# Clock fillers on TensorE, placed differently, in a convolution attention, token attention and expert layer kernel

## The chip, the cores and the metric

The kernel runs on one core of a Trainium2 chip. The metric is the device time of one execution in microseconds; the time before is the median of three runs. A profile of one further execution tells where the time goes.

## What is computed

The input `x` is 2 images of 64 channels and 16 by 16 pixels, so 512 tokens of 64 channels. Three layers follow one another, each with a residual:

```python
# 1: attention over pixels, 4 heads of 16, on group-normed x
q, k, v = (conv1x1(group_norm(x), w, b) for w, b in qkv)
x = x + conv1x1(softmax(q.T @ k / 4) @ v.T, pw, pb)
# 2: token attention, on layer-normed tokens t (B = 2, N = 256, C = 64)
n = layernorm(t)
attn = softmax((n @ Wq.T) @ (n @ Wk.T).T)
attn = attn / (1e-6 + attn.sum(axis=1, keepdims=True))
bn = batchnorm((n - attn.T @ n) @ Wt.T + bt)
t = t + n + relu(bn)
# 3: mixture of 8 experts, one expert per token, capacity 80
h = layernorm(t)
logits = h @ gate_w + gate_b
idx = argmax(softmax(logits)); pos = running count of idx
buf[idx, pos] = h                      # dispatch
y = relu(buf @ w1 + b1) @ w2 + b2      # two layers per expert
t = t + y[idx, pos] * prob             # combine
```

The result is written back as images of channels.

## The kernel before, in words

Everything fits on the chip at once. The 512 tokens are 4 chunks of 128, two per image; a function with the argument `b` does one image, one with `ch` one chunk, one with `gr` four of the eight experts. Five programs, one per engine (`block.sync`, `block.gpsimd`, `block.tensor`, `block.scalar`, `block.vector`), run side by side. Each is a straight list of calls written out by hand, and an engine executes its list in that order. Between engines only semaphores order the work: `then_inc` at the end of an instruction, `wait_ge` ahead of one. A semaphore's name tells what it announces (`xs1_ok`, `oh_ok`).

In TensorE's list, `keep_warm(n, k)` (L402) issues `n` matmuls of a 128 by 128 tile of ones against 512 columns of ones, in bf16, into PSUM bank `k`. Nothing reads the result. These are the clock fillers. They wait for nothing, so TensorE executes them as soon as it has come to them, and what stands behind them in the list comes after them. How many stand at each place is in two tuples, `W` and `WF` (L208, L209).

The steps that the change touches, in the order of TensorE's list, with what they wait for:

- `residual(1)` (L549) adds the input of image 1 to the bank that holds the pixel attention's output. `layer1_proj(0)` (L571) then projects image 0's tokens for the token attention; it waits for `xs1_ok`, which VectorE sets when the low half of those tokens is written (L1142).
- `out_proj(1)` and `out_proj_T(1)` (L555, L561) finish image 1's pixel attention. `layer1_qkT(0)` (L581) transposes the queries and keys of image 0 once VectorE has written their low halves (L1159); ScalarE copies them out (L901). One filler, `layer1_proj(1)`, two fillers, and `energy(0)` (L589), which waits for ScalarE's copy. Then three fillers, `layer1_qkT(1)`, four fillers, `energy(1)`.
- `offsets` (L629) multiplies the attention weights; VectorE and ScalarE finish the layer, three fillers and the bias rows of the experts lie beside that (L622, L662, with one and eight rows of the array in use).
- `t1_T(b)` (L637) transposes the new tokens, ScalarE copies them out (L916), and `gate(b)` (L645) multiplies them with the gate's weights. Between the transposes and the gate matmuls of each image stand the fillers `W[13]` and `W[15]`.
- Two bias steps follow `gate(1)`, then the fillers `W[16]`, then `counts()` (L603, L605), which counts the tokens of each expert. It waits for `oh_ok`: VectorE's routing (L1222 to L1232), a chain of six small operations on the logits that ends with the one-hot matrix.
- Behind the counts one filler stands (`W[21]`), and VectorE works out the slots (L1242, L1247) and the dispatch matrices (L1253), which `dispatched` (L677) waits for. The expert layers (L691, L702), the combination (L718) and the way back to images (L806, L811) follow.

Of the kernel before, what the change touches and what calls it, by code (L numbers as in the profile page):

```python
# [51 lines left out]
def build(nc, x, gn_w, gn_b, qw, qb, kw, kb, vw, vb, pw, pb, a_wq, a_wk, a_wv, a_bv, a_wt, a_bt,  # L52
          a_gamma, a_beta, a_mean, a_var, gate_w, gate_b, w1, b1, w2, b2, out):
    ctx = ExitStack()
    with ctx:
# [149 lines left out]
        s = {n: sem(n) for n in names}  # L205

        IDENT16_OK, TRI_OK, SLOTNO_OK, SLOTID_OK, IDBASE_OK, PREFER_OK = range(1, 7)
        W = (8, 3, 2, 0, 0, 0, 2, 1, 3, 4, 2, 3, 0, 2, 0, 2, 5, 0, 0, 0, 0, 1, 0)  # L208
        WF = (0, 0, 1, 2, 0)  # L209
        block = ctx.enter_context(nc.Block())  # L210

        def twice(ap, shape):
# [183 lines left out]
        def _(pe):  # L396
            mm = nc.tensor.matmul

            def keep_warm(n, k):

                for _k in range(n):
                    mm(bank[k][:, :], ones_bf[:, :], ones_bf[:, :].unsqueeze(1).to_broadcast([P, 4, P]), start=True, stop=True,  # L402
                       skip_group_check=True)

            pe.wait_ge(s["c_warm"], 1)
            keep_warm(W[0], 3)

# [7 lines left out]

            keep_warm(W[1], 3)
            pe.wait_ge(s["d_vecg"], 32)
            nc.tensor.transpose(bank[6][:, 0:2], vecg[:, :], ident[0:2, 0:2]).then_inc(s["vecg_T"], 1)
            pe.wait_ge(s["d_wvp"], 16)
            nc.tensor.transpose(bank[1][:, 0:C], wvp_n[0:C, :], ident[0:C, 0:C]).then_inc(s["wvp_T"], 1)  # L420
            keep_warm(W[2], 3)
            pe.wait_ge(s["d_vec"], 32)
            nc.tensor.transpose(bank[2][:, 0:2], vecs[:, :], ident[0:2, 0:2]).then_inc(s["vec_T"], 1)
            keep_warm(W[3], 3)

# [41 lines left out]
            def maxima(b):  # L467

                pe.wait_ge(s["s_max"], HP * b + 2)
                for c in range(CPB):  # L470
                    last = mm(bank[QSB[b]][:, c * P:(c + 1) * P], nz[:, b, c, :], ident[:, :], start=False, stop=True,
                              skip_group_check=True)
                last.then_inc(s["qs_ps"], 1)

            def scores_T(b):

                pe.wait_ge(s["qs_ok"], b + 1)
                for hp in range(HP):
                    for m in range(CPB):
                        for h in (2 * hp, 2 * hp + 1):  # L480
                            last = mm(bank[SB[b] + h][:, m * NTOK:(m + 1) * NTOK], qk[head(h), b, 1, m * P:(m + 1) * P],  # L481
                                      qs[head(h), b, :], start=True, stop=True)
                    last.then_inc(s["sT_ps"], 1)
# [21 lines left out]
            def sums_spread(b):  # L505

                pe.wait_ge(s["rinv_ok"], b + 1)
                for c in range(CPB):
                    for h in range(HEADS):
                        g = c * HEADS + h  # L510
                        last = mm(bank[TRB[b]][head(h), NTOK + c * P:NTOK + (c + 1) * P], rinv[:, b, g:g + 1].to_broadcast([P, HR]),
                                  ident[:, :], start=True, stop=True)
                last.then_inc(s["rb_ps"], 1)
# [29 lines left out]
            def residual(b):  # L543

                pe.wait_ge(s[("e_ok", "ot_ok")[b]], (HP + 1, 1)[b])
                pe.wait_ge(s["c_table"], IDENT16_OK)
                for k in range(2):
                    for c in range(CPB):
                        mm(bank[TB[b]][:, c * C:(c + 1) * C], xr[:, k, c * P:(c + 1) * P], ident16[:, rows(b)],  # L549
                           start=(k == 0 and c == 0), stop=False, skip_group_check=True)  # L550

            def out_proj(b):
                pe.wait_ge(s["ot_ok"], b + 1)
                for c in range(CPB):
                    last = mm(bank[TB[b]][:, c * C:(c + 1) * C], ot[:, b, c * P:(c + 1) * P], pwt[:, 0:C],  # L555
                              start=False, stop=True, skip_group_check=True)
                last.then_inc(s["t0_ok"], 1)
# [6 lines left out]
            def layer1_proj(b):  # L564

                pe.wait_ge(s["w1_ok"], 1)
                pe.wait_ge(s["bn_Bs"], 1)
                pe.wait_ge(s["xs1_ok"], b + 1)
                for c in range(CPB):
                    for k in range(2):  # L570
                        last = mm(bank[XB[b]][:, c * OW:(c + 1) * OW], xs1[:, b * NTOK + c * P:b * NTOK + (c + 1) * P],  # L571
                                  w16[:, k, :], start=(k == 0), stop=(k == 1))
                last.then_inc(s["p1_ps"], 1)

            def layer1_qkT(b):
                pe.wait_ge(s["c_table"], IDENT16_OK)
                pe.wait_ge(s["qk1_lo"], CPB * (b + 1))
                xt = bank[XB[b]][0:C, ST1].bitcast(F16)
                for q in range(2):
                    for c in range(CPB):  # L580
                        last = nc.tensor.transpose(xt[:, q * NTOK + c * P:q * NTOK + (c + 1) * P],  # L581
                                                   qkt[:, b * CPB + c, q * C:(q + 1) * C], ident16[:, :])
                last.then_inc(s["qk1_T"], 1)

            def energy(b):

                pe.wait_ge(s["qk1_ok"], b + 1)
                for c in range(CPB):
                    mm(bank[EB[b][c]][:, 0:NTOK], qk1[:, b, 0, c * P:(c + 1) * P], qk1[:, b, 1, :],  # L589
                       start=True, stop=True).then_inc(s["en_ps"], 1)  # L590
# [144 lines left out]
            maxima(1)  # L735
            keep_warm(WF[2], 6)
            scores_T(1)
# [10 lines left out]
            out_proj_T(0)  # L748
            sums_spread(1)
            residual(1)  # L750
            layer1_proj(0)
            out_proj(1)
            out_proj_T(1)
            layer1_qkT(0)
            keep_warm(W[7], 3)
            layer1_proj(1)
            keep_warm(W[6], 3)
            energy(0)
# [657 lines left out]
```

## Time and profile before

| | |
|---|---|
| median of 3 runs | 60.75 us (60.68 to 60.85) |
| profiled execution | 60.63 us, of which 58.7 us from the first to the last instruction |
| TensorE, matmuls | 49.9 us busy (85%), 457 instructions |
| VectorE / ScalarE / GpSimd | 35.8 / 25.9 / 21.5 us busy |
| mean granted TensorE clock | 0.942 of full speed |
| fillers (L402) | 39 matmuls, 14.6 us busy |
| chain of waits that ended last | TensorE 62%, VectorE 16%, "issue" 7% |

The span is what the profile covers; the execution's own time is 1.9 us longer. TensorE's clock has two levels, 2.4 GHz (granted share 1.0) and 1.2 GHz (0.5). Busy time of TensorE is modelled from the start of a matmul to the end of its last result, and consecutive matmuls overlap, so the distance between the starts of two matmuls tells better what one costs its successor. In the timeline, rows of one line that follow each other are merged ("x4"), and what stands in brackets is the idle time of that engine before the row and what ended it.

### The profile page before, as it was taken

The page shows a single profiled execution, that of the slowest core. Times are in us where ns is not written, and L with a number is a line of the kernel's source. Part 1 is how long each engine was busy: PE and PEld are TensorE (multiplying, and loading weights), DVE is VectorE, ACT ScalarE, POOL GpSimd, SP SyncE. Part 2 cuts the span into 40 slices and gives each one's busy share as a digit, 9 for nine tenths or more (in the row PEclk, how much of TensorE's full clock was granted, in tenths as well). Part 3 has the DMA queues.
Part 4 walks back from the last instruction along what each step waited for, and adds up shares of the span by engine and source line. Part 5 has one row for each costly group of instructions (what it writes and reads, how often), then busy time and mean ns, then how long its engine had stood idle before and what let it go on. Part 6 is the DMA issues. An engine that isn't in the chain of part 4 may idle for free.

```text
span 58.7 us, 1325 instructions
## 1 busy us (share of the span) xinstructions
PE 49.9 (85%) x457; PEld 30.5 (52%) x457; DVE 35.8 (61%) x147; ACT 25.9 (44%) x65; POOL 21.5 (37%) x47
## 2 busy tenths in 40 slices
PE   2999789889979999918699999998998799999900
PEld 0434356665546575615332379563432579899500
DVE  3962523959841524687657098993743959987700
ACT  0019550341687949305350789535910392224020
POOL 5922105373893055970711000595000049900000
PEclk9999999999999999999656999999855999999999
DMA  0310011379999000000000000000000000000011
GB/s 0 112 38 9 1 13 22 44 212 208 213 196 240 2 0 0 0 0 0 17 0 0 0 0 6 0 0 0 0 0 0 0 0 11 0 0 11 0 48 47
DMA packets 3911, 2.13 MB, mean 36 GB/s; under 512 B 1591, under 2 KB 3903, under 8 KB 3904
## 3 DMA queue, kind: packets, MB, share of 16 engines
q1 hardware_dynamic: 3608, 1.97, 16.6%
q10 hardware_dynamic: 296, 0.07, 0.5%
q8 instruction: 4, 0.07, 0.5%
q14 instruction: 3, 0.02, 0.2%
HBM read 1.90 MB, written 0.13 MB: 35 GB/s over the span
## 4 chain that ended last, share of the span: by engine, by line
PE 62%; DVE 16%; issue 7%; ACTq 6%; ACT 4%; DVEq 0%
PE pair L402 13%; PE pair L481 4%; PE pair L457 4%; PE pair L494 4%; PE pair L718 3%; ACTq L823 3%; PE pair L629 3%; PE pair L677 3%; DVE hid L1276 3%; ACTq L821 2%; PE pair L662 2%; DVE nz L1067 2%; PE pair L622 2%; PE pair L811 2%; DVE lve L1121 2%
## 5 line engine op out<-in xcount | busy, mean ns | idle before, releaser
L402 PE MATMUL pair<-ones_bf 128*128 128x512 bf16 x39 | 14.6, 494 | 1.1 <-DVE ones_bf L1014 1.1
L370 POOL TENSOR_TENSOR w<-w,w 128x512 f16<-128x512 f32 x4 | 4.6, 1160 | 10.0 <-ACT w L955 10.0
L402 PEld LDWEIGHTS pair<-ones_bf 128*128 128x128 bf16 x39 | 3.8, 118 | 5.8 <-issue 3.9
L377 POOL TENSOR_SCALAR comb<-slotrow,slotid 80x512 f16<-80x512 f16 x2 | 3.4, 1717 | 7.4 <-ACT slotrow L933 7.4
L1067 DVE TENSOR_REDUCE nz<-pair 128x4 f32<-128x1024 f32 x4 | 4.8, 1223 | 1.6 <-PE pair L457 1.6
L858 ACT ACTIVATE e<-pair 128x1024 f32<-128x1024 f32 x4 | 3.9, 1021 | 0.9 <-PE pair L481 0.9
L347 POOL TENSOR_TENSOR lrs<-lve,mhalf 128x2 f32<-128x2 f32 x4 | 2.8, 711 | 2.1 <-DVE lve L1121 1.9
L825 ACT ACT_TABLE_LOAD x1 | 1.3, 1283 | 4.2 <-issue 4.2
L1264 DVE TENSOR_SCALAR comb<-slotrow,slotid 80x512 f16<-80x512 f16 x6 | 2.5, 443 | 0.7 <-ACT slotrow L933 0.7
L1163 DVE TENSOR_REDUCE nmax<-pair 128x1 f32<-128x256 f32 x4 | 1.6, 414 | 1.9 <-PE pair L589 1.9
L457 PE MATMUL pair<-qk 32*128 32x256 f32 x32 | 2.3, 397 | 0.5 <-ACT lw L867 0.5
L481 PE MATMUL pair<-qs,qk 32*128 32x256 f32 x32 | 2.3, 400 | 0.4 <-DVE qs L1072 0.4
L702 PE MATMUL pair<-w,hid 128*80 128x64 f32 x32 | 2.6, 236 | 0.0
L955 ACT ACTIVATE w<-w 128x512 f16<-128x512 f32 x4 | 2.6, 664 | 0.0
L702 PEld LDWEIGHTS pair<-w,hid 128*80 128x80 f32 x32 | 2.5, 152 | 0.1
L901 ACT ACTIVATE qk<-pair 64x512 f16<-64x512 f16 x2 | 1.2, 592 | 2.8 <-PE pair L581 2.8
L896 ACT ACTIVATE qkt<-p1s 128x128 f16<-128x128 f32 x4 | 1.1, 310 | 3.0 <-DVE p1s L1150 3.0
L677 PE MATMUL pair<-disp,x2t 128*128 128x320 f16 x8 | 1.7, 297 | 0.6 <-DVE disp L1253 0.6
L494 PE MATMUL pair<-e,vone 128*32 128x256 f32 x32 | 2.1, 384 | 0.0
L1150 DVE TENSOR_SCALAR p1s<-pair,lrs 128x96 f32<-128x96 f32 x4 | 1.1, 312 | 1.7 <-PE pair L571 1.7
L718 PE MATMUL pair<-y,comb 80*128 80x64 f16 x64 | 2.1, 193 | 0.1
L481 PEld LDWEIGHTS pair<-qs,qk 32*128 32x128 f32 x32 | 1.5, 184 | 1.1 <-DVE qs L1072 0.7
(214 smaller groups left out, 112.7 us busy)
## 6 DMA issues: line engine op xcount, KB each, us to landing
w<-in_L_ffn_w_dram SPq DMA_DIRECT2D x3, 512.0 KB, 6.9
xa<-in_x_dram SPq DMA_DIRECT2D x1, 128.0 KB, 2.1
out_dram<-osb SPq DMA_DIRECT2D x2, 64.0 KB, 2.2
wqk_n<-in_L_conv_qw_dram ACTq DMA_DIRECT2D x1, 32.0 KB, 2.3
wqk_n<-in_L_conv_kw_dram ACTq DMA_DIRECT2D x1, 32.0 KB, 2.3
wvp_n<-in_L_conv_vw_dram SPq DMA_DIRECT2D x1, 32.0 KB, 2.2
wp_n<-in_L_conv_pw_dram SPq DMA_DIRECT2D x2, 16.0 KB, 2.1
w1a_n<-in_L_attn_Wt_dram SPq DMA_DIRECT2D x1, 32.0 KB, 2.3
```

The source lines that it names most:

```text
L347: g.tensor_tensor(lrs[:, k, chs(b)], lve[:, k, chs(b)], mhalf[:, :], ALU.pow).then_inc(s[rs], 1)
L370: g.tensor_tensor(w1_16[:, 1, z, :, :], w1_32[:, :].rearrange("d (e p h) -> d e h p", e=NE, h=FH)[:, z, :, :], w1_16[:, 0, z, :, :], ALU.s ...
L377: g.tensor_scalar(comb[:, e, :], slotrow[:, :], slotid[:, e:e + 1], None, ALU.is_equal).then_inc(s["comb_ok2"], 1)
L402: mm(bank[k][:, :], ones_bf[:, :], ones_bf[:, :].unsqueeze(1).to_broadcast([P, 4, P]), start=True, stop=True, skip_group_check=True)
L457: last = mm(bank[SB[b] + h][:, c * NTOK:(c + 1) * NTOK], qk[head(h), b, 0, c * P:(c + 1) * P], qk[head(h), b, 1, :], start=True, stop=True)
L481: last = mm(bank[SB[b] + h][:, m * NTOK:(m + 1) * NTOK], qk[head(h), b, 1, m * P:(m + 1) * P], qs[head(h), b, :], start=True, stop=True)
L494: last = mm(bank[PVB[b]][head(h), 0:NTOK], vone[:, m, b, h, :], e32[:, b, h, m, :], start=(m == 0), stop=(m == 1))
L677: last = mm(bank[DB[gr]][:, 0:SG], x2t[:, ch, :], disp[:, ch, gr * SG:(gr + 1) * SG], start=(ch == 0), stop=(ch == NCH - 1))
L702: last = mm(YB[gr][0:CAP, e * C:(e + 1) * C], hid[:, gr, h, o:o + CAP], w2_32[:, e, h, :], start=False, stop=(h == FH - 1), skip_group_che ...
L718: last = mm(bank[DB[b]][:, c * C:(c + 1) * C], comb[:, e, (b * CPB + c) * P:(b * CPB + c + 1) * P], y16[:, k, e * C:(e + 1) * C], start=(g ...
L858: a.activation(e32[:, b, hp * 2:(hp + 1) * 2, :, :].rearrange("p h m n -> p h (m n)"), pair[SB[b] // 2 + hp][:, :, :], ACT.Exp, scale=QSCA ...
L1067: v.tensor_reduce(out, pair[SB[b] // 2 + hp][:, :, :].rearrange("p h (c n) -> p h c n", c=CPB), AX, ALU.max, negate=True).then_inc(s["s_ma ...
```

## The change

Three counts in the tuples differ, and one call is new. `W[13]` goes from 2 to 3 (ahead of `gate(0)`), `W[15]` from 2 to 4 (ahead of `gate(1)`), `W[16]` from 5 to 2 (ahead of `counts()`), and `WF[1]` from 0 to 4, used by a new call between `residual(1)` and `layer1_proj(0)`. The new fillers write the same bank 3 as their neighbours. In sum there are 43 fillers in place of 39.

```diff
-        W = (8, 3, 2, 0, 0, 0, 2, 1, 3, 4, 2, 3, 0, 2, 0, 2, 5, 0, 0, 0, 0, 1, 0)
-        WF = (0, 0, 1, 2, 0)
+        W = (8, 3, 2, 0, 0, 0, 2, 1, 3, 4, 2, 3, 0, 3, 0, 4, 2, 0, 0, 0, 0, 1, 0)
+        WF = (0, 4, 1, 2, 0)
...
             sums_spread(1)
             residual(1)
+            keep_warm(WF[1], 3)
             layer1_proj(0)
             out_proj(1)
```

## Rows read from the trace of the kernel before

**Rows 1.** The page: granted clock in 40 slices, and the fillers' group.

```profile
PEclk9999999999999999999656999999855999999999
...
L402 PE MATMUL pair<-ones_bf 128*128 128x512 bf16 x39 | 14.6, 494 | 1.1 <-DVE ones_bf L1014 1.1
```

**Rows 2.** Stretches: busy us of each engine (instructions), granted clock, DMA share.

```profile
25.00:28.25 3.25, 1.43 (x14) 0.93 (x11) 2.60 (x14) 0.91 (x3) 1.25 (x3) 1.00 0.01 3
28.50:31.50 3.00, 3.00 (x14) 1.15 (x15) 1.88 (x8) 1.13 (x3) 1.19 (x3) 0.50 0.02 5
34.60:38.00 3.40, 3.40 (x24) 2.61 (x24) 3.07 (x18) 2.75 (x10) 0.64 (x1) 1.00 0.01 2
38.60:41.90 3.30, 3.03 (x23) 1.71 (x22) 2.13 (x15) 2.17 (x7) 1.74 (x3) 1.00 0.00 0
42.00:45.00 3.00, 3.00 (x12) 0.96 (x10) 1.21 (x8) 0.77 (x3) 0.00 (x0) 0.50 0.00 0
45.50:55.50 10.00, 9.57 (x156) 8.22 (x156) 8.44 (x33) 3.80 (x10) 3.42 (x2) 1.00 0.01 3
```

**Rows 3.** Timeline around the projection: start, us, engine, line, operation, idle before.

```profile
24.86 0.29 PE L549 MATMUL pair<-ident,xr 128*128 128x64 f16 x4
...
25.75 0.43 DVE L1142 TENSOR_TENSOR xs<-pair,xs 64x256 f16<-64x256 f32 x1
...
26.33 0.33 PE L571 MATMUL pair<-w,xs 128*128 128x96 f16 x4 [1.18 <-DVE xs L1142]
```

**Rows 4.** Timeline of the token attention, from projection to second energies.

```profile
26.77 0.54 DVE L1150 TENSOR_SCALAR p1s<-pair,lrs 128x96 f32<-128x96 f32 x2 [0.59 <-PE pair L571]
...
28.41 0.61 PE L581 MATMUL pair<-ident,qkt 128*64 128x128 f16 x4 [0.80 <-DVE qkt L1159]
28.44 0.43 DVE L1142 TENSOR_TENSOR xs<-pair,xs 64x256 f16<-64x256 f32 x1
...
29.05 0.59 ACT L901 ACTIVATE qk<-pair 64x512 f16<-64x512 f16 x1 [1.02 <-PE pair L581]
...
29.67 1.05 PE L402 MATMUL pair<-ones_bf 128*128 128x512 bf16 x2
29.98 0.54 DVE L1150 TENSOR_SCALAR p1s<-pair,lrs 128x96 f32<-128x96 f32 x2 [1.11 <-PE pair L571]
...
30.66 0.60 PE L589 MATMUL pair<-qk 64*128 64x256 f16 x2
30.68 0.60 DVE L1159 TENSOR_TENSOR qkt<-p1s,qkt 128x64 f16<-128x64 f32 x2
...
32.20 0.41 PE L581 MATMUL pair<-ident,qkt 128*64 128x128 f16 x4
...
32.65 0.59 ACT L901 ACTIVATE qk<-pair 64x512 f16<-64x512 f16 x1 [1.78 <-PE pair L581]
...
33.52 0.39 PE L589 MATMUL pair<-qk 64*128 64x256 f16 x2
```

**Rows 5.** Timeline from the gate's transposes to the slots.

```profile
39.24 0.59 PE L402 MATMUL pair<-ones_bf 128*128 128x512 bf16 x2
...
39.97 0.24 PE L645 MATMUL pair<-g,t1T 128*128 128x8 f16 x4
...
40.18 0.59 PE L402 MATMUL pair<-ones_bf 128*128 128x512 bf16 x2
...
40.91 0.24 PE L645 MATMUL pair<-g,t1T 128*128 128x8 f16 x4
...
42.45 2.31 PE L402 MATMUL pair<-ones_bf 128*128 128x512 bf16 x5
42.58 0.19 DVE L1232 TENSOR_TENSOR onehot<-cand,cmax 128x32 bf16<-128x32 f32 x1
...
44.56 0.23 PE L603 MATMUL pair<-onehot,tri 128*128 128x32 bf16 x1
...
44.96 0.19 DVE L1242 TENSOR_TENSOR sprod<-pair,onehot 128x32 f32<-128x32 f32 x1 [1.72 <-PE pair L605]
```

## The prediction

> **What bounds the kernel now.** I read the page first. TensorE is busy 85% of the span, and the chain of waits that ended last lies on it for 62%. Then the clock: in the 40 slices of 1.47 us the digits fall twice, to 6 5 6 and to 8 5 5 [rows 1], and everywhere else they are full. The table of stretches says what TensorE was doing [rows 2]. It had matmuls in 1.43 of 3.25 us before the first fall, and from 28.50 to 31.50 the granted share is 0.50, the lower level of 1.2 GHz. Before the second fall, from 38.60 to 41.90, it was busy 3.03 of 3.30 us, and yet the share is 0.50 again from 42.00 to 45.00. In both slow stretches TensorE is busy all the time (3.00 of 3.00), VectorE and ScalarE are not: there TensorE is the bound. From 45.50 on it is busy 9.57 of 10 us at the full 2.4 GHz.
>
> Last the timeline, for what TensorE does while slow. Much of it is fillers, which nobody needs. Five of them run from 42.45, and the counts behind them start at 44.56 [rows 5]: a filler costs its successor (44.56 - 42.45) / 5 = 0.42 us at 1.2 GHz, so 0.21 at 2.4 GHz. The counts' own input, the one-hot matrix, was written by 42.58 + 0.19 = 42.77. So the kernel waits 1.8 us there for fillers. Likewise the first energies start at 30.66, behind two slow fillers that began at 29.67, though ScalarE had their input copied by 29.05 + 0.59 = 29.64 [rows 4].
>
> **Part 1, four fillers ahead of the projection.** They start when `residual(1)` is through, at about 25.0 (its row starts at 24.86 with four small matmuls), and take 4 x 0.21 = 0.84 us: till 25.9. The projection cannot start before VectorE's write ends at 25.75 + 0.43 = 26.18; it started at 26.33 after 1.18 us of idle TensorE, so a semaphore costs 0.15 [rows 3]. So the fillers lie wholly in that idle time and cost nothing. If the cover were gone, because the clock were already low, they would end at 25.0 + 4 x 0.42 = 26.7 and the projection would be 0.35 late. Queued behind them is only TensorE's own list; who waits for the projection is VectorE's scaling at 26.77.
>
> What they bring is the clock, and this the rows of before can't show; I bound it. From below: nothing, the clock falls at 28.4 as before. From above: it stays at 2.4 GHz. The nearest rows are the stretch from 34.60 to 38.00, in which TensorE worked all of 3.40 us, and after which it kept the full clock, and the stretch from 25.00 to 28.25, which lost it with 1.43 us of work. With the fillers the latter has some 2.3. They are matmuls of the full array, as the fillers in the stretches that kept the clock are. I take the upper value.
>
> Then the token attention at full speed, step by step [rows 4]:
> - `layer1_qkT(0)` starts at 28.41 as before, as it waits for VectorE. ScalarE's copy started 29.05 - 28.41 = 0.64 after it when slow; for image 1, at full clock, 32.65 - 32.20 = 0.45. So the copy runs from 28.86 to 29.45.
> - `layer1_proj(1)` waits for VectorE's write, 28.44 + 0.43 = 28.87, and 0.15: it starts at 29.02. VectorE scales its result 26.77 - 26.33 = 0.44 later (image 0 [rows 3, 4]): 29.46, where it was 29.98. The low halves follow at the same distance, 30.68 - 29.98 = 0.70, with 0.60 of their own: done at 30.76.
> - The two fillers behind the projection end at about 29.6, where the first energies start, in place of 30.66. Three more fillers then end at 30.5.
> - `layer1_qkT(1)` waits for the low halves: 30.76 + 0.15 = 30.91, where it was 32.20. **Saved: 1.29.**
>
> What is late next is VectorE's and ScalarE's chain through the low halves, not TensorE, so more clock would bring nothing here. Behind 32.20 the trace of before is at full clock: the second energies at 33.52 and what follows keep their distances, and come 1.29 earlier.
>
> **Part 2, three more at the gates.** The gate matmuls of image 0 start at 39.97 for their input; two fillers started at 39.24 [rows 5]. A third starts 2 x 0.21 later, at 39.67, and is through by 39.88: free. For image 1 fillers start at 40.18; four take 0.86, till 41.04, and the gate matmuls started at 40.91. So `gate(1)` is 0.13 late, I take 0.14. The bounds are 0 and 0.43 (two whole fillers). The routing waits for it, and so the one-hot matrix comes at 42.77 + 0.14 = 42.91.
>
> **Part 3, three fewer ahead of the counts**, with the clock kept at 42.0. The two bias steps took TensorE from 40.91 to 42.45; 0.14 later, and two fillers at 0.21, it is free at 43.0. The counts then wait for the one-hot matrix and 0.15: 43.06, where they were 44.56. **Saved: 1.50.** They need 44.96 - 44.56 = 0.40 to release VectorE when slow; I take 0.05 off for the clock (bounds 0 and 0.20). What is late next is VectorE, which stood idle for 1.72 us ahead of the product that uses the counts: the 1.55 fit into that, and not much more would. If the clock still falls there, the two fillers end at 42.45 + 0.14 + 2 x 0.42 = 43.43 and 1.13 is saved.
>
> Why I take it that the gate fillers hold the clock: ahead of the second fall TensorE was idle for only 0.27 of 3.30 us [rows 2], but what it did there, beside four fillers, were bias steps on one and eight rows of the array and small transposes and gate matmuls. From 34.60 to 38.00 it was busy with five fillers and the full-array products of the offsets, and kept its clock. The change makes the one stretch more like the other; this likeness is all that the rows give. The Trainium skill ("TensorE: Matmul & The Clock Gate", "Why this matters for your kernels") has it that idle gaps between bursts of matmuls drop the clock. The trace agrees at the first fall and not at the second, where there was hardly a gap; by that rule fillers in a busy stretch would do nothing for the clock, and the time that of the first rival below.
>
> **The sum.** 1.29 + 1.50 + 0.05 = 2.84, all on the chain, since everything behind the counts waits for them and the rest from 45.50 runs at full clock already. GpSimd and the DMA engines have nothing to do from 42.00 to 45.00 (0.00 and 0.00 [rows 2]), so neither holds the dispatch back. Against the profiled execution's own 60.63 us (span 58.7 and 1.9 around it) this makes 57.79. The median before is 0.12 above that execution, so I say 57.9.
>
> **The rivals.**
> - *The second fall stays*: the gate fillers go into a stretch that had hardly a gap, and change nothing for the clock. For it: 3.03 of 3.30 busy and it fell. Against it: 3.40 of 3.40 before 38.00 and it didn't. It saves 1.29 + 1.13 = 2.42, and as the dispatch now comes earlier it lies partly in the slow stretch: a stretch of before lost at most 1.2 to 1.3 slices [rows 1], 1.8 to 1.9 us, of which I put 0.7 on the dispatch. 60.75 - 1.7 = **59.0**.
> - *The first fall stays*: the four fillers don't hold the clock. For it: TensorE still idles for the 0.80 us ahead of 28.41 [rows 4], right where the clock falls. It saves part 3 alone: 60.75 - 1.55 = **59.2**.
> - *The falls come at other places in each execution*, so that a place for fillers helps only in some. Then the times of one kernel would spread by what a fall costs; they lie within 0.17 us, with the profiled one 0.05 below. Only the removed fillers would pay, 1.1 us: **59.6**. The Trainium skill (same page, "Part 1: The HAM clock gate") calls the moment at which the clock rises "run-variable". No two traces here can be compared yet; the three times speak against it.
> - *Nothing is gained*: the chain through VectorE and ScalarE is as long as TensorE's, and the fillers only filled it. Against it: the counts started 1.8 us after their input. **60.7.**
> - *Slower*: the three fillers taken out ahead of the counts were what kept the clock for the dispatch and the experts. TensorE then idles while VectorE makes the slots, and the clock falls there and stays low over the small matmuls of the experts and the combination, the stretch from 45.50 of which 9.57 of 10 us are busy [rows 2]. Fully slow until the combination ends it would cost up to the 7.6 us that it takes; weight loads bound part of it (8.22 of 10), so I take half, 3.8: 60.75 - 2.84 + 3.8 = **61.7**. It decides from 2.84 on. Against it: the stretch from 42.00 to 45.00 held those fillers at the low clock, and the clock rose with them only at the end; and the stretch itself is dense work.
>
> **How the numbers follow.** The forecast of 57.9 has 0.60, the second fall staying 0.13, the first fall staying 0.09, wandering falls 0.06, nothing 0.04, slower 0.08. Faster by over 0.3%, about what a measurement of this kernel can tell from no change, is 0.60 + 0.13 + 0.09 + 0.06 = 0.88; within 0.3% 0.04; slower 0.08. The forecast's own range is 57.5 (bounds of parts 2 and 3) to 58.3. The range to 59.3 takes in the next two rivals and leaves 0.18 out.
>
> **What would show each step.** In the changed kernel's profile: no digit below 9 in the clock's slices between the start and the end; the four new fillers between the small residual matmuls and the projection, which still starts at 26.3; `layer1_qkT(1)` at 30.9; `gate(0)` unmoved against its transposes, `gate(1)` 0.14 later against its own; the counts no longer behind fillers but 0.15 behind the one-hot matrix, at about 41.8; the dispatch at about 43.0. I am wrong if a stretch of 0.5 remains, or if a new one lies in the dispatch or the experts.

## The result, and the profile after

The changed kernel takes 58.86 us in the median of four executions (58.04 to 60.47), the kernel before 60.80 (60.68 to 62.41) beside it. The ratio is 0.960 (95% interval 0.947 to 0.973), which leaves out executions that the measurement counts as disturbed. So it is 1.9 us faster where I had forecast 2.9, inside the range, and its executions lie 2.4 us apart.

The profiled execution has a span of 57.3 us against 58.7. Its own time is 60.47 us: 3.2 us lie around the span, where the others of that measurement have 1.9. I compare spans, therefore. From the page of the changed kernel, the granted clock in 40 slices and the fillers:

```profile
span 57.3 us, 1333 instructions
...
PEclk9999999999999999999999999999996569999999
...
L402 PE MATMUL pair<-ones_bf 128*128 128x512 bf16 x43 | 13.9, 438 | 1.1 <-DVE ones_bf L1015 1.1
```

The two dips of before [rows 1] are gone, and a new one stands in slices 31 to 33. A filler's record lasts 438 ns in the mean in place of 494. The stretches, with the same columns as [rows 2]:

```profile
25.50:28.85 3.35, 2.28 (x18) 1.18 (x15) 2.70 (x14) 0.91 (x3) 1.35 (x3) 1.00 0.03 7
29.00:39.90 10.90, 10.86 (x72) 6.37 (x72) 8.24 (x43) 6.75 (x21) 4.17 (x7) 1.00 0.00 1
40.00:43.30 3.30, 2.62 (x17) 1.16 (x15) 2.48 (x15) 2.23 (x7) 0.00 (x0) 1.00 0.00 0
43.45:46.60 3.15, 3.15 (x22) 2.25 (x23) 1.69 (x8) 1.43 (x4) 0.77 (x1) 0.50 0.00 0
47.60:54.00 6.40, 6.40 (x114) 5.87 (x112) 5.48 (x23) 1.62 (x5) 1.50 (x1) 1.00 0.01 3
```

From 29.00 to 39.90, where the token attention lies, TensorE has its full clock (1.00). From 43.45 to 46.60, which is the dispatch and the first expert layer, it has 0.50. Just ahead of that, from 40.00 to 43.30, TensorE was busy 2.62 of 3.30 us. Ahead of the transposes, from 25.50 to 28.85, it was busy 2.28 of 3.35 us with the new fillers, where before had 1.43 of 3.25 [rows 2].

The timeline that answers to [rows 3, 4]:

```profile
25.48 1.03 PE L402 MATMUL pair<-ones_bf 128*128 128x512 bf16 x4
26.82 0.33 PE L571 MATMUL pair<-w,xs 128*128 128x96 f16 x4 [0.32 <-DVE xs L1143]
...
28.90 0.38 PE L581 MATMUL pair<-ident,qkt 128*64 128x128 f16 x4 [0.80 <-DVE qkt L1160]
...
31.39 0.38 PE L581 MATMUL pair<-ident,qkt 128*64 128x128 f16 x4
```

The four fillers stand at 25.48, and 0.32 us of idle time are still left between them and the projection. From the first transposes at 28.90 to the second at 31.39 it is 2.49 us; before, 28.41 to 32.20 was 3.79. And what answers to [rows 5]:

```profile
38.39 0.81 PE L402 MATMUL pair<-ones_bf 128*128 128x512 bf16 x3
...
39.12 0.24 PE L645 MATMUL pair<-g,t1T 128*128 128x8 f16 x4
...
40.19 0.24 PE L645 MATMUL pair<-g,t1T 128*128 128x8 f16 x4
...
41.54 0.60 PE L402 MATMUL pair<-ones_bf 128*128 128x512 bf16 x2
...
41.87 0.19 DVE L1233 TENSOR_TENSOR onehot<-cand,cmax 128x32 bf16<-128x32 f32 x1
...
42.20 0.18 PE L603 MATMUL pair<-onehot,tri 128*128 128x32 bf16 x1
...
42.55 0.19 DVE L1243 TENSOR_TENSOR sprod<-pair,onehot 128x32 f32<-128x32 f32 x1
...
43.45 1.23 PE L677 MATMUL pair<-disp,x2t 128*128 128x320 f16 x4 [0.77 <-DVE disp L1254]
```

The counts at 42.20 now start 0.14 us behind the end of the one-hot matrix (41.87 + 0.19), not behind fillers. From the first gate at 39.12 to the counts it is 3.08 us; before it was 44.56 - 39.97 = 4.59. The combination and the last transposes, from the same view:

```profile
49.89 2.03 PE L718 MATMUL pair<-y,comb 80*128 80x64 f16 x64
...
52.92 1.18 PE L812 MATMUL pair<-ident,yt 128*64 128x128 f32 x8
```

Two things eat into this gain. The dispatch to the start of the combination takes 49.89 - 43.45 = 6.44 us, at the low clock in its first part. And the whole program is later from its first microseconds on. The two timelines, the kernel before and then the changed one, at the start, where not an instruction differs (of before, the last transposes too):

```profile
4.73 0.81 PE L402 MATMUL pair<-ones_bf 128*128 128x512 bf16 x3
...
7.14 1.14 PE L431 MATMUL pair<-xn,wqk 64*128 64x256 f32 x8 [0.41 <-DVE xn L1054]
...
54.52 1.18 PE L811 MATMUL pair<-ident,yt 128*64 128x128 f32 x8
```

```profile
5.00 1.20 PE L402 MATMUL pair<-ones_bf 128*128 128x512 bf16 x3
...
7.63 1.13 PE L431 MATMUL pair<-xn,wqk 64*128 64x256 f32 x8 [0.40 <-DVE xn L1055]
```

Three fillers last 0.81 us in the one and 1.20 in the other, and the first projection of the pixels starts at 7.14 and at 7.63. In the changed kernel's execution TensorE's clock rose later: the first entry in the trace's record of the clock stands at 5.82 us, in that of before at 4.44. (The page's digits are 9 ahead of that entry too, where nothing is recorded; the changed kernel's first eight fillers start between 1.1 and 4.1 us, some 0.43 apart, which is the spacing at the low clock.) So 0.49 us were gone before any changed instruction ran.

### The profile page after: what moved, and what is told of

The parts are those of the page before. It is cut to its first block, busy times and chain, and to the rows that moved or that the text cites. A ratio compares the mean times of both kernels' runs of the same rounds, so it can differ in the third digit from the quotient of the medians.

```text
span 57.3 us, 1333 instructions
## 1 busy us (share of the span) xinstructions
PE 49.3 (86%) x461; PEld 31.2 (54%) x461; DVE 35.2 (61%) x147; ACT 26.2 (46%) x65; POOL 21.4 (37%) x47
## 4 chain that ended last, share of the span: by engine, by line
PE 72%; DVE 16%; issue 3%; ACT 3%; DVEq 0%
PE pair L402 17%; PE pair L702 4%; PE pair L677 4%; PE pair L481 4%; PE pair L457 4%; PE pair L494 4%; PE pair L718 3%; PE pair L629 3%; PE pair L691 3%; DVE nz L1068 2%; PE pair L812 2%; DVE lve L1122 2%; PE pair L807 2%; PE pair L502 1%; PE pair L595 1%
## 5 line engine op out<-in xcount | busy, mean ns | idle before, releaser
L402 PE MATMUL pair<-ones_bf 128*128 128x512 bf16 x43 | 13.9, 438 | 1.1 <-DVE ones_bf L1015 1.1
L677 PE MATMUL pair<-disp,x2t 128*128 128x320 f16 x8 | 2.5, 468 | 0.8 <-DVE disp L1254 0.8
L1265 DVE TENSOR_SCALAR comb<-slotrow,slotid 80x512 f16<-80x512 f16 x6 | 2.0, 351 | 1.0 <-ACT slotrow L934 1.0
L1277 DVE TENSOR_SCALAR hid<-pair,b1col 128x80 f32<-128x80 f32 x8 | 1.8, 288 | 0.9 <-PE pair L691 0.9
L629 PEld LDWEIGHTS pair<-us,e 128*128 128x128 f32 x16 | 1.9, 192 | 0.1
```

What stands on the lines that cost most here:

```text
L629: last = mm(bank[XB[b]][:, m * (C + 1):(m + 1) * (C + 1)], e1[:, b, c, m * P:(m + 1) * P], us[:, b * CPB + c, :], start=False, stop=(c == ...
L677: last = mm(bank[DB[gr]][:, 0:SG], x2t[:, ch, :], disp[:, ch, gr * SG:(gr + 1) * SG], start=(ch == 0), stop=(ch == NCH - 1))
```

## The experiments

The theory after this result: the moment at which the chip raises or lowers the clock lies at another place of the program in every execution, so that a thin stretch of TensorE's work is hit in some executions and not in others; the change covers the stretch ahead of the projection and leaves the one between the gates and the dispatch thin. The rivals: the removed fillers alone paid; or their removal is what makes the dispatch slow.

What tells this apart is the granted clock of each execution, which every timed execution lists with its span. All of them, with those of the kernel before that ran beside:

| kernel | executions | at 0.99 of the clock or more | their spans, us | the others: clock | spans, us | median time, us |
|---|---|---|---|---|---|---|
| before (with e1 to e10) | 25 | 4 | 56.6 to 57.1 | 0.879 to 0.943 | 58.8 to 61.1 | 60.9, 61.1 and 60.8 |
| the change (six first runs, e7) | 12 | 5 | 56.1 to 56.5 | 0.940 to 0.970 | 57.0 to 58.7 | 58.9, 59.0 |
| e1, projection alone | 5 | 3 | 56.6 to 56.8 | 0.905, 0.933 | 59.1, 59.5 | 58.7 |
| e5, counts alone | 4 | 0 | | 0.912 to 0.970 | 57.2 to 58.3 | 59.6 |
| e2, gates and counts | 4 | 0 | | 0.915 to 0.970 | 57.2 to 60.0 | 60.1 |
| e3, no gate fillers | 4 | 0 | | 0.960 to 0.969 | 56.4 to 57.0 | 59.2 |
| e4, more behind the counts | 4 | 4 | 55.9 to 56.8 | | | 58.4 |
| e8, the same, not at the gates | 6 | 6 | 55.9 to 56.6 | | | 58.5 |
| e6, none ahead of the counts | 4 | 0 | | 0.941 to 0.971 | 57.1 to 57.9 | 59.8 |
| e10, behind the counts only | 4 | 0 | | 0.937 to 0.970 | 57.1 to 58.2 | 59.9 |
| e9, none from the projection on | 4 | 0 | | 0.822 to 0.849 | 59.5 to 60.3 | 61.8 |

The kernel before, too, has executions at full clock, at 58.5 to 59.0 us, which the three times that I had did not show. Against those the change is worth some 0.5 us of span (56.6 to 57.1 against 56.1 to 56.5). The rest of its gain is that fewer executions have slow stretches, and shorter ones. Of the 0.5, an estimate gives 0.26 to the fillers taken out ahead of the counts: in before the second gate stands 0.94 behind the first, the bias steps take 1.35 at full clock (40.19 to 41.54), and five fillers 5 x 0.21 = 1.05, 3.34 in sum where the change has 3.08. e1, which keeps the five, has spans of 56.6 to 56.8 at full clock, like the kernel before. What the rest is stays open; the start alone moves by that much between the two profiles shown above (7.14 and 7.63).

The experiments ran in three sessions, each on another chip, and the kernel before was at full clock in 2 of 7, 0 of 11 and 2 of 7 executions; so shares are best compared within a session. In the first, e1 has 3 of 5, e4 4 of 4, e3 and e5 0 of 4. In the second, the change has 3 of 6, e8 6 of 6, e6 and e9 0 of 4. In the third, e2 and e10 have 0 of 4, and the change did not run beside them.

That the moment differs, and where the fall then comes, the profiles show. The clock's first rise lies between 3.9 us (e9) and 7.0 us (e6) of the span. In the five profiles where one fall comes around the counts or the dispatch 37.5 us behind that rise (before, the change, e3, e5, e6), it moves along with the rise: from 41.7 us (e3, rise at 4.13) to 44.5 us (e6, rise at 6.99).

**e7, the change again**, with no edit.

> The changed kernel once more, unaltered, for how its executions spread. Theory (the moment at which the chip decides on the clock lies differently against the kernel in each execution, and the change covers the stretch ahead of the projection but not the one around the counts): some executions at full clock throughout, near 58.1 us, the others with one slow stretch in or ahead of the dispatch, 58.9 to 59.7 us; none with two. Before: executions at full clock near 58.5 to 59.0 us and, more of them, 60.7 to 61.6 us with two slow stretches. Rival (the first runs were chance, the change only moved the mean): a spread as wide as before's, up to 61 us.

Measured: 58.96 us (58.19 to 60.62), three of six executions at full clock, one at 0.970, two at 0.940 and 0.942. So theory in kind, but not "none with two": the last two lost twice as much clock as one stretch costs (which stretches, their clock alone does not tell). Its profile fell on an execution without a slow stretch, and so shows what the prediction had been worked out for. The clock's slices, and the timeline:

```profile
PEclk9999999999999999999999999999999999999999
```

```profile
7.34 1.14 PE L431 MATMUL pair<-xn,wqk 64*128 64x256 f32 x8 [0.40 <-DVE xn L1055]
...
28.61 0.38 PE L581 MATMUL pair<-ident,qkt 128*64 128x128 f16 x4 [0.80 <-DVE qkt L1160]
...
31.09 0.38 PE L581 MATMUL pair<-ident,qkt 128*64 128x128 f16 x4
...
38.83 0.24 PE L645 MATMUL pair<-g,t1T 128*128 128x8 f16 x4
...
41.92 0.18 PE L603 MATMUL pair<-onehot,tri 128*128 128x32 bf16 x1
...
43.17 0.93 PE L677 MATMUL pair<-disp,x2t 128*128 128x320 f16 x4 [0.77 <-DVE disp L1254]
...
48.77 2.05 PE L718 MATMUL pair<-y,comb 80*128 80x64 f16 x64
...
51.83 1.18 PE L812 MATMUL pair<-ident,yt 128*64 128x128 f32 x8
```

First to second transposes 2.48 us, first gate to counts 3.09, dispatch to combination 5.60. The slow execution above has 2.49, 3.08 and 6.44: the low clock in the dispatch costs 0.84 us. The last transposes start 54.52 - 51.83 = 2.69 us earlier than before's, though the start is 0.20 later (7.34 against 7.14).

**e1, the projection's fillers alone:**

```diff
-W[13], W[15], W[16] = 3, 4, 2
+W[13], W[15], W[16] = 2, 2, 5
```

> Part 1 alone: four fillers ahead of the projection, the gates and the counts as before (2, 2 and 5 fillers). Theory (each part pays by itself, by the clock): the fall at 28.4 is gone and the first energies and second transposes come 1.29 us earlier against the projection; the five fillers ahead of the counts stay, slow or fast depending on where the clock falls now: 59.0 to 59.6 us. Rival (only the removed fillers paid, the clock's falls are where chance puts them): no change, 60.7 us, and a slow stretch of about 3 us near the projection in its trace.

Measured: 58.70 us (58.48 to 61.36). Neither the theory nor the rival: three executions at full clock, near 58.6 us, and two at 61.1 and 61.4. Clock and timeline of one of the latter:

```profile
PEclk9999999999999999999999999998555589999996
```

```profile
29.20 0.38 PE L581 MATMUL pair<-ident,qkt 128*64 128x128 f16 x4 [0.80 <-DVE qkt L1160]
...
31.68 0.38 PE L581 MATMUL pair<-ident,qkt 128*64 128x128 f16 x4
...
42.37 2.31 PE L402 MATMUL pair<-ones_bf 128*128 128x512 bf16 x5
44.47 0.23 PE L603 MATMUL pair<-onehot,tri 128*128 128x32 bf16 x1
```

The saving at the token attention is there (29.20 to 31.68, 2.48 us). But the clock fell behind it, and then the five fillers ahead of the counts run slow again, 42.37 to 44.47, as before.

**e5, fewer fillers ahead of the counts alone:**

```diff
-W[13], W[15], WF[1] = 3, 4, 4
+W[13], W[15], WF[1] = 2, 2, 0
```

> Part 3 alone: two fillers ahead of the counts in place of five, nothing else changed. Theory: the fall at the token attention stays, the counts start 1.1 us (slow clock) to 1.5 us (full clock) earlier: 59.2 to 59.7 us. Rival (the three removed fillers were what kept the clock for the dispatch): a slow stretch in the dispatch and the expert layers takes the gain back, 60.7 us or more.

Measured: 59.57 us (59.07 to 60.25), the theory's time, but not by its way. Clock and timeline:

```profile
PEclk9999999999999999999999999999995579999998
```

```profile
28.89 0.38 PE L581 MATMUL pair<-ident,qkt 128*64 128x128 f16 x4 [0.80 <-DVE qkt L1160]
...
31.38 0.38 PE L581 MATMUL pair<-ident,qkt 128*64 128x128 f16 x4
...
43.32 1.22 PE L677 MATMUL pair<-disp,x2t 128*128 128x320 f16 x4 [0.77 <-DVE disp L1254]
...
49.79 2.03 PE L718 MATMUL pair<-y,comb 80*128 80x64 f16 x64
```

Here the token attention ran at full clock without any filler ahead of the projection (28.89 to 31.38, 2.49 us); in this execution the fall came elsewhere, in the dispatch, 43.32 to 49.79, 6.47 us. The rival has a point, the dispatch is slow; but that costs 0.87 against the 5.60 of e7, and does not take the gain of the counts back. None of its four executions is at full clock, though.

**e2, the gates and the counts without the projection's fillers:**

```diff
-WF = (0, 4, 1, 2, 0)
+WF = (0, 0, 1, 2, 0)
```

> The change without its four fillers ahead of the projection. Theory (those fillers remove the slow stretch of the token attention, which comes in most executions of the kernel before and costs 1.3 us): in some executions a slow stretch between the projection and the offsets again, so spread from 58.1 to 60.5 us with a median about 0.5 to 1 us above the changed kernel's 58.9. Rival (the moment decides alone and the fillers there do nothing): the same spread as the changed kernel, median 58.9.

Measured: 60.09 us (59.15 to 62.45), no execution at full clock, and one us above the changed kernel: what the theory expects, but four executions do not settle it, and the change did not run beside them. In its profile the slow stretch is at the token attention, and longer than before's:

```profile
PEclk9999999999999999999555569999999999999999
```

```profile
28.43 0.61 PE L581 MATMUL pair<-ident,qkt 128*64 128x128 f16 x4 [0.80 <-DVE qkt L1160]
...
32.61 0.64 PE L581 MATMUL pair<-ident,qkt 128*64 128x128 f16 x4
```

The transposes are 4.18 us apart. Of the four profiles without fillers ahead of the projection (before, e2, e5, e9) two have a slow stretch there, and in e9 it begins right behind, at 31.2 us; of the eight with them, none. Those that start alike tell most. In before and e2 the clock first rises at 4.44 and 4.09 us and falls 23.9 us later; e3 and e4, which have the fillers, rise at 4.13 and 4.68 and keep the clock through that moment. But e9, without them and with its rise at 3.90, kept it there too. So that the fillers hold the clock here is likely, not shown.

**e3, the change without the gate fillers:**

```diff
-W[13], W[15] = 3, 4
+W[13], W[15] = 2, 2
```

> The change without its three fillers around the gates (2 and 2, as before); four ahead of the projection and two ahead of the counts as in the change. Theory of the prediction (the gate fillers hold the clock through the counts): the clock falls around the counts or the dispatch in all executions, 0.4 to 1.0 us slower than the changed kernel's median of 58.9. Rival (they only delay the gate by 0.14 and the clock does not ask for them): 58.7 us, and the same share of disturbed executions as the changed kernel.

Measured: 59.15 us (58.49 to 59.89), no execution at full clock (0.960 to 0.969). In its profile the clock falls at 41.7 us, at the counts:

```profile
PEclk9999999999999999999999999999975599999996
```

By the median it is 0.2 to 0.3 us above the changed kernel, less than the theory's least, and its spans (56.4 to 57.0) are not longer than the changed kernel's (56.1 to 58.7). So neither the theory nor the rival is borne out. Four executions do not settle the share at full clock either: with that of the changed kernel, 5 of 12, four misses in a row would come up one time in nine. The same holds of e2.

**e4, three fillers ahead of the counts and four behind:**

```diff
-W[16], W[21] = 2, 1
+W[16], W[21] = 3, 4
```

> The change with three fillers ahead of the counts and four behind them, in the idle time of TensorE ahead of the dispatch (0.77 us in the changed kernel's trace). Theory (the slow stretch in the dispatch comes from the little work that TensorE does between the gates and the dispatch, and it comes or not as the moment of the decision lies differently in each execution): no slow stretch in the dispatch, all executions near the fastest of the changed kernel, 58.0 to 58.4 us. Rival (the low clock of the dispatch has another cause, and the fillers only stand in the way): 58.9 us or more, with the slow stretch still there.

Measured: 58.43 us (57.90 to 58.73), four of four at full clock: theory. Beside it e3 and e5 have none of four each.

**e8, as e4, with the gates as before:**

```diff
-W[13], W[15], W[16], W[21] = 3, 4, 2, 1
+W[13], W[15], W[16], W[21] = 2, 2, 3, 4
```

> Four fillers ahead of the projection, two and two at the gates (as before), three ahead of the counts and four behind them. It differs from e4 in the three gate fillers alone. Theory (what counts is work in the idle time behind the counts; the gate fillers only delay the second gate by 0.14): all executions without a slow stretch, 0.1 us below e4: 57.8 to 58.6 us. Rival (the gate fillers hold the clock through the counts): a slow stretch in some executions, 58.9 us and more.

Measured: 58.46 us (57.77 to 58.94), six of six at full clock; ratio to the kernel before 0.953 (0.948 to 0.959). The theory's time; the 0.1 us under e4 can't be told. Its rival fell: with work behind the counts the gate fillers are not needed to hold the clock. The clock's digits are all 9, as in e7; the timeline:

```profile
41.25 0.82 PE L402 MATMUL pair<-ones_bf 128*128 128x512 bf16 x3
41.92 0.18 PE L603 MATMUL pair<-onehot,tri 128*128 128x32 bf16 x1
...
42.02 1.02 PE L402 MATMUL pair<-ones_bf 128*128 128x512 bf16 x4
43.16 0.94 PE L677 MATMUL pair<-disp,x2t 128*128 128x320 f16 x4
```

The three fillers at 41.25 do not delay the counts (41.92, as in e7), and the four at 42.02 do not delay the dispatch (43.16, in e7 43.17); both wait for VectorE alone. At full clock this version is no faster than the change (spans 55.9 to 56.6 against 56.1 to 56.5). It gains because no execution lost the clock: none took above 58.94 us, where the change ran beside it up to 60.62; with e4 it is ten of ten at full clock against five of twelve.

**e6, no filler ahead of the counts:**

```diff
-W[16] = 2
+W[16] = 0
```

> The change with no filler at all ahead of the counts. Theory (at full clock the counts already wait for the one-hot matrix, two fillers are wholly hidden): no time saved in executions at full clock, 58.0 us, and at least as many with a slow stretch at the dispatch as in the changed kernel: median 58.9 to 59.7 us. Rival (the fillers ahead of the counts still stand on the path): 0.2 to 0.4 us faster than the changed kernel.

Measured: 59.80 us (59.14 to 60.30), none at full clock. So no time was won, and the profile says why:

```profile
42.50 0.18 PE L603 MATMUL pair<-onehot,tri 128*128 128x32 bf16 x1 [0.60 <-DVE onehot L1233]
```

TensorE idles for 0.60 us ahead of the counts, waiting for the one-hot matrix: the two fillers of the change are not on the path. Whether it is worse than the change four executions don't settle.

**e10, four behind the counts and none ahead:**

```diff
-W[13], W[15], W[16], W[21] = 3, 4, 2, 1
+W[13], W[15], W[16], W[21] = 2, 2, 0, 4
```

> As e8, with no filler ahead of the counts: four ahead of the projection, two and two at the gates, none ahead of the counts, four behind them. Theory (the work in the idle time right ahead of the dispatch is what is missing, whichever side of the counts it stands): all executions at full clock, as e8, 57.8 to 58.9 us. Rival (it takes the fillers on both sides): a slow stretch in the dispatch in some executions, median 59 us or more.

Measured: 59.93 us (59.53 to 60.48), none at full clock: the rival. Set against e8, which has three more ahead of the counts and six of six, both sides are wanted; the two ran in different sessions.

```profile
PEclk9999999999999999999999999999555569999998
```

```profile
42.67 0.21 PE L603 MATMUL pair<-onehot,tri 128*128 128x32 bf16 x1
...
42.80 1.87 PE L402 MATMUL pair<-ones_bf 128*128 128x512 bf16 x4
44.46 1.27 PE L677 MATMUL pair<-disp,x2t 128*128 128x320 f16 x4
```

The clock fell before the counts, and the four fillers behind them, slow, last 1.87 us and hold the dispatch till 44.46, 1.79 behind the counts where it is 1.25 in e7 (41.92 to 43.17): a filler that is free at full clock stands in the way at the low one.

**e9, none from the projection on:**

```diff
-W = (8, 3, 2, 0, 0, 0, 2, 1, 3, 4, 2, 3, 0, 3, 0, 4, 2, 0, 0, 0, 0, 1, 0)
-WF = (0, 4, 1, 2, 0)
+W = (8, 3, 2, 0, 0, 0, 0, 0, 0, 0, 0, 0, 0, 0, 0, 0, 0, 0, 0, 0, 0, 0, 0)
+WF = (0, 0, 1, 2, 0)
```

> All fillers from the projection on taken out; those of the first 20 us stay. Theory (fillers cost nothing where TensorE idles and hold the clock): the clock is low from the projection to the dispatch in nearly all executions, two slow stretches or more; what the fillers took on the chain is saved, so 60 to 62 us. Rival (the fillers themselves were the cost and the real work holds the clock well enough): 58 us or less.

Measured: 61.79 us (61.38 to 62.22), 1.3% slower than the kernel before (ratio 1.013, 1.007 to 1.020): theory, with one long slow stretch in the profile in place of two.

```profile
PEclk9999999999999999999995555555555579999996
```

Low from slice 22 to slice 33, from 31.2 us on: what follows the second transposes of the token attention, the gates and the dispatch.

## Why the prediction came out as it did

Step by step, against the profile of e7, which has the clock that the prediction assumed, and the profiled execution of the change:

- **Part 1** held in its sizes. The fillers cost nothing (0.32 us of idle time left), the projection still waits for VectorE alone, and the transposes are 2.48 and 2.49 us apart where 30.91 - 28.41 = 2.50 was worked out. Saved 1.30, forecast 1.29. That it is the fillers that hold the clock there e2 and the profiles that start alike make likely; in e5 it held there without them.
- **Part 2** held in its cost: the first gate stands 0.73 behind its first filler (38.39 to 39.12), as before (39.24 to 39.97); the second 1.07 behind the first in place of 0.94, so 0.13 late. What it was to bring, the clock through the counts, did not come reliably (see below), and e8 has it without these fillers.
- **Part 3** held in its sizes: gate to counts 3.08 and 3.09 in place of 4.59, saved 1.51 and 1.50, forecast 1.50. The counts release VectorE after 0.35 in place of 0.40, as I took it. Over all, the last transposes of e7 are 2.69 earlier and its start 0.20 later, so 2.89 were saved behind the start; the sum was 2.84.
- **The step that failed** is that the clock is kept through the counts and the dispatch. I had the change's own stretches without a digit below 9; a mean clock of 0.99 or more came up in 5 of 12 executions. In the profiled one the clock falls in the dispatch (43.45 to 46.60 at 0.50), behind the counts, which takes back 0.84 us; by my own sign (a new stretch of 0.5 in the dispatch) the prediction was wrong there. Where it falls in the other six no profile shows; their clock, 0.940 to 0.970, is that of one or two such stretches. I had priced nearly this with the first rival (0.7 on the dispatch), but put it at 0.13 of chance, where the clock falls in more than half of the executions.
- **What the sum left out** is the start. It took the start of before for granted; the clock rises there at another moment in each execution, 0.49 us of difference in the two profiles. 2.84 - 0.49 - 0.84 = 1.51, and the last transposes are 54.52 - 52.92 = 1.60 earlier.
- **Luck** has a part in the number. The three times of before that I started from lay close to that of the profiled execution, which has two falls; had they been like the four at 58.5 to 59.0 us, the same change would have brought some 0.5 us. And the median of the changed kernel lies where it does because about as many of its first executions lost the clock as kept it.

Of the rivals, the one that I gave 0.06, that the falls come at other places in each execution, is what the runs show. How widely they spread differs by session: in the second, ten of before's eleven executions lie between 60.80 and 61.67 us, at 0.932 to 0.943 of the clock. I had set the rival against the three times of before, which lay within 0.17 us. Three were too few: with 25 more, times from 58.50 to 63.04 us came up. But its price was wrong too: I had only the removed fillers paying then, while a covered stretch also pays in an execution whose fall would have come there. The slower rival, which I gave 0.08, had the place: the clock fell in the dispatch, where TensorE waits for VectorE's slots. Its price of 3.8 us was wrong, as the clock came back behind it (1.00 from 47.60) and 0.84 were lost. Whether the removed fillers had held it there stays open; e1 and e3, which ran beside each other and differ only in five or two fillers ahead of the counts, have 3 of 5 and 0 of 4 at full clock, which speaks for it.

## What to carry to other kernels

A filler of TensorE in idle time is free, and one on the path cost 0.42 us here where the clock was low and 0.21 where it was full; look in the timeline for fillers that end behind the input of what they delay, and put them where the engine would idle instead. A place that falls to the low clock in one profile is one draw: read the granted clock of several executions, count those at full clock, and cover a thin stretch on both sides, here with three fillers ahead of the counts and four behind. Fillers that remove a fall at one place may only show the next thin stretch behind it, and fillers that are free at full clock may stand in the way at the low one, as e10 shows.

## What the hardware showed that I had not expected

The clock is not a property of the program alone. The same kernel ran with a mean granted clock of 0.879 to 1.000 (before) and 0.940 to 1.000 (changed), 4.5 us apart at the most for the one (3.1 us within one session, 58.50 to 61.58). At the start, too: three fillers between the same neighbours took 0.81 and 1.20 us. The Trainium skill ("TensorE: Matmul & The Clock Gate", "Part 1: The HAM clock gate") calls the number of slow matmuls at a kernel's start "run-variable". The traces agree: the first rise lies at 3.9 to 7.0 us. The same page of the Trainium skill ("Why this matters for your kernels") advises against idle gaps between bursts of matmuls, as they drop the clock. The first fall of before agrees with that in kind only, for the gaps ahead of it were short, 1.18 and 0.80 us [rows 3, 4]. The second does not agree: ahead of it TensorE was busy 3.03 of 3.30 us [rows 2]. What exactly the chip weighs there the runs do not settle.
